# GpSimd's scatter loop written out, waits inside its indirect DMAs, and eleven small indirect DMAs ahead of it

### What does this kernel compute?

```python
m = relu(h_E @ W1_w.T + W1_b)
m = relu(m @ W2_w.T + W2_b)
m = m @ W3_w.T + W3_b
dh = segment_sum(m, src, num_segments=6250) / 30.0
h = layernorm(x + dh, ln1_g, ln1_b)
dh2 = relu(h @ d1_w.T + d1_b) @ d2_w.T + d2_b
out = layernorm(x + layernorm(h + dh2, ln2_g, ln2_b))   # the last one without gain and bias
```

### Which lines change?

GpSimd's loop over blocks becomes 391 written-out blocks, so every wait is a comparison with a constant; the empty instruction before each indirect DMA is dropped, so the wait before it can become a part of the DMA instruction. Ahead of the first scatter GpSimd fills a source and an index tile and issues six plain indirect writes to tables of their own (rows of 128, 32 or 256 elements, 32 to 128 of them), waits, four accumulating ones, waits, one gather, and waits.

```diff
+PROBES = ((128, 128, False), (64, 128, False), (127, 128, False), (32, 128, False), (128, 32, False),
+          (128, 256, False))
...
+            nc.gpsimd.memset(probe_src[:], 0.0).then_inc(pool_step, 1)
+            nc.gpsimd.iota(probe_i[:], [[0, 1]], base=0, channel_multiplier=1).then_inc(pool_step, 1)
+            pool.wait_ge(pool_step, 4)
+            for k, (n, w, add) in enumerate(PROBES):
+                pool.indirect_dma_start(
+                    probe_tab[k], bass.IndirectOffsetOnAxis(ap=probe_i[0:n, 0:1], axis=0),
+                    probe_src[0:n].rearrange("p a b -> p (a b)")[:, 0:w], None).then_inc(probed, 16)
+            pool.wait_ge(probed, 16 * len(PROBES))
+            for k in range(4):
+                n, w, add = PROBES[k]
+                pool.indirect_dma_start(
+                    probe_tab[k], bass.IndirectOffsetOnAxis(ap=probe_i[0:n, 0:1], axis=0),
+                    probe_src[0:n].rearrange("p a b -> p (a b)")[:, 0:w], None,
+                    compute_op=ALU.add).then_inc(probe_added, 16)
+            pool.wait_ge(probe_added, 64)
+            pool.indirect_dma_start(probe_src[:, 0], None, probe_tab[0],
+                                    bass.IndirectOffsetOnAxis(ap=probe_i[:, 0:1], axis=0)).then_inc(probe_gathered, 16)
+            pool.wait_ge(probe_gathered, 16)
...
             def scatter(s):
                 after(pool, sums_ready, s)
                 after(pool, rows_chosen, s)
-                for t in range(TPB if s.base is not None else min(TPB, TILES - s.n * TPB)):
-                    if s.base is None:
-                        wait_for_table(s.n * TPB + t)
-                    else:
-                        after(pool, scattered[t], s.ahead(-1), 16)
-                    table = tables[TABLE_ORDER[t] if s.base is not None else table_of(s.n * TPB + t)]
-                    apart(pool)
+                for t in range(min(TPB, TILES - s.n * TPB)):
+                    wait_for_table(s.n * TPB + t)
                     pool.indirect_dma_start(
-                        table, bass.IndirectOffsetOnAxis(ap=dest[s.slot][:, t:t + 1], axis=0),
+                        tables[table_of(s.n * TPB + t)], bass.IndirectOffsetOnAxis(ap=dest[s.slot][:, t:t + 1], axis=0),
                         sums[s.slot][:, t, :], None, compute_op=ALU.add).then_inc(scattered[t][s.slot], 16)
 
-            for s in steps(pool, BLOCKS, SLOTS, BODY, SLOTS, TILES // TPB):
-                if s.ahead(SLOTS).exists(BLOCKS):
-                    scatter(s.ahead(SLOTS))
+            for n in range(BLOCKS):
+                scatter(Step(None, n, SLOTS))
```

More of the change, by code:

```diff
@@ L150, in build @@
         tables = [nc.dram_tensor(f"node_sums{t}", (ROWS, H), F32, kind="Internal").ap() for t in range(TABLES)]
+        probe_tab = [nc.dram_tensor(f"probe_tab{k}", (P, w), F32, kind="Internal").ap()
+                     for k, (n, w, add) in enumerate(PROBES)]
         rows_ps = ps("rows_ps", [P, TPB, P])
@@ L165, in build @@
         trash = sb("trash", [P, 1])
+        probe_i = sb("probe_i", [P, 1], I32)
+        probe_src = sb("probe_src", [P, 2, P])
         ones3 = sb("ones3", [3, P], BF16)
@@ L241, in build @@
         pe_const = sem("pe_const")
+        probed = sem("probed")
+        probe_added = sem("probe_added")
+        probe_gathered = sem("probe_gathered")
         edges_in = sems("edges_in", SLOTS)
@@ L436, in table_of @@
                 return FIRST_TABLES[tile] if tile < len(FIRST_TABLES) else TABLE_ORDER[tile % TPB]
+            nc.gpsimd.memset(probe_src[:], 0.0).then_inc(pool_step, 1)
[16 more added lines that the diff above has]
+            pool.wait_ge(probe_gathered, 16)
+            users = {}
             def wait_for_table(tile):
-                before = [i for i in range(tile) if table_of(i) == table_of(tile)]
-                if before:
-                    after(pool, scattered[before[-1] % TPB], Step(None, before[-1] // TPB, SLOTS), 16)
-                else:
-                    pool.wait_ge(tables_zeroed[table_of(tile)], 16 * ZERO_DMAS[table_of(tile)])
+                table = table_of(tile)
+                if table in users:
+                    before = users[table]
+                    after(pool, scattered[before % TPB], Step(None, before // TPB, SLOTS), 16)
+                else:
+                    pool.wait_ge(tables_zeroed[table], 16 * ZERO_DMAS[table])
+                users[table] = tile
             def scatter(s):
```

### What does the profiler show before the change?

The page is one execution under the profiler, slowest core; times in us unless marked ns, Lnnn a source line. Parts: engine busy times, 40 slices in busy tenths (PEclk is TensorE's granted clock), DMA queues, the critical chain, the costliest instruction groups (busy, mean ns, idle before and its releaser), DMA issues.

```text
span 3111.5 us, 45801 instructions
## 1 busy us (share of the span) xinstructions
PE 2278.0 (73%) x12069; PEld 1458.5 (47%) x12069; DVE 1582.2 (51%) x8325; ACT 844.5 (27%) x1428; POOL 2518.2 (81%) x1642
## 2 busy tenths in 40 slices
PE   6777777777777777777777777777777777777387
PEld 3544444444444444444444444444444444544265
DVE  5545454455454545444544454545454544544496
ACT  2222222222222222222222222222222222222167
POOL 4888888888888888888888888888888888888773
PEclk8888888888888888888888888888888888888699
DMA  9666666666666666666666666666666665666540
GB/s 294 117 111 103 103 110 103 110 104 109 104 109 110 103 109 105 103 110 103 110 103 110 103 110 109 104 103 110 109 104 103 110 110 97 117 103 136 104 133 34
DMA packets 294921, 345.48 MB, mean 111 GB/s; under 512 B 32883, under 2 KB 233078, under 8 KB 294262
## 3 DMA queue, kind: packets, MB, share of 16 engines
q0 software_dynamic: 225072, 102.53, 36.9%
q1 hardware_dynamic: 69702, 241.62, 24.1%
HBM read 224.02 MB, written 120.00 MB: 111 GB/s over the span
## 4 chain that ended last, share of the span: by engine, by line
DMA 46%; POOL 33%; issue 16%; DVE 3%; PE 1%; POOLq 1%; ACT 0%; SPq 0%; DVEq 0%; ACTq 0%
DMA node_sums<-sums,dest 45%; POOL node_sums L456 33%; DVE y L854 1%; DVE stats L829 1%; DMA edge_in<-edges_t 0%; POOLq L133 0%; PE h_ps L690 0%; DVE mean_var L839 0%; PE h_ps L681 0%; DVE dh_x L848 0%; ACT normed L550 0%; DMA node_sums<-x_sb 0%; DVE sums L870 0%; DVE scaled L863 0%; DVE count_now L847 0%
## 5 line engine op out<-in xcount | busy, mean ns | idle before, releaser
L456 POOL DMA_INDIRECT node_sums<-sums,dest x1563 | 2425.9, 1552 | 510.3 <-issue 353.3
L600 PE MATMUL h_ps<-edge_in,weights_sb 128*128 128x512 f32 x1564 | 976.9, 759 | 22.9 <-DMA edge_in<-edges_t 22.9
L592 PE MATMUL rows_ps<-ident,ids_now 128*128 128x128 f32 x1564 | 300.5, 325 | 724.0 <-DVE same L769 722.6
L487 ACT ACTIVATE h<-h_ps,weights_sb 128x512 f32<-128x512 f32 x391 | 268.7, 687 | 1691.8 <-PE h_ps L600 1691.8
L780 DVE TENSOR_SCALAR dest_f<-rank,trash 128x4 f32<-128x4 f32 x391 | 97.4, 249 | 1195.5 <-DMA node_sums<-sums,dest 1195.3
L592 PEld LDWEIGHTS rows_ps<-ident,ids_now 128*128 128x128 f32 x1564 | 197.2, 161 | 745.8 <-issue 723.9
L600 PEld LDWEIGHTS h_ps<-edge_in,weights_sb 128*128 128x128 f32 x1564 | 345.1, 244 | 295.0 <-issue 270.9
L612 PE MATMUL h_ps<-weights_sb,h 128*128 128x128 f32 x3128 | 469.8, 294 | 0.0
L769 DVE SCALAR_TENSOR_TENSOR same<-rows_ps,ids_now,not_before 128x128 fp32r<-128x128 f32 x1564 | 455.7, 347 | 7.5 <-PE rows_ps L592 2.6
L612 PEld LDWEIGHTS h_ps<-weights_sb,h 128*128 128x128 f32 x3128 | 395.3, 198 | 107.7 <-issue 107.7
L789 DVE TENSOR_SCALAR hot_p<-iota,ids_now 128x128 bf16<-128x128 bf16 x1564 | 428.6, 299 | 0.0
(11 more groups left out here) (79 smaller groups left out, 942.4 us busy)
## 6 DMA issues: line engine op xcount, KB each, us to landing
edge_in<-edges_t SPq DMA_DIRECT2D x391, 512.0 KB, 3.6
node_sums<-sums,dest POOLq DMA_INDIRECT x1563, 3.4
tab_in<-node_sums SPq DMA_DIRECT2D x52, 256.0 KB, 3.5
node_sums<-x_sb SPq DMA_DIRECT2D x4, 1728.0 KB, 16.3
node_sums<-x_sb SPq DMA_DIRECT2D x12, 576.0 KB, 3.7
out<-normed SPq DMA_DIRECT2D x13, 256.0 KB, 2.0
x_sb<-x SPq DMA_DIRECT2D x6, 512.0 KB, 4.4
src_sb<-src_cols SPq DMA_DIRECT2D x1, 766.0 KB, 23.3
```

The lines of the kernel that those rows point to most:

```text
L456: pool.indirect_dma_start(table, bass.IndirectOffsetOnAxis(ap=dest[s.slot][:, t:t + 1], axis=0), sums[s.slot][:, t, :], None, compute_op=A ...
L487: nc.scalar.activation(h1[s.slot % 2][:], h1_ps[s.slot % 2][:], ACT.Relu, bias=b1_sb[:, 0:1]).then_inc(h1_ready[s.slot], 1)
L592: mm = nc.tensor.transpose(rows_ps[:, t, :], ids_now[s.slot][:, 0, t:t + 1].to_broadcast([P, P]), ident[:])
L600: mm = nc.tensor.matmul(h1_ps[s.slot % 2][:], w1_sb[:, k, :], edge_in[s.slot][:, k, :], start=(k == 0), stop=(k == KC - 1))
```

### How long did it take before?

| | before |
|---|---|
| time, median of 3 runs | 3116.51 us (3111.23 to 3118.04) |
| span of the profiled execution, first to last instruction | 3111.5 us |
| GpSimd busy | 2518.2 us (81%) |
| TensorE matmuls busy | 2278.0 us (73%) |
| VectorE busy | 1582.2 us (51%) |
| mean granted TensorE clock | 0.854 of full speed |
| DMA traffic | 345.48 MB, 111 GB/s |

### What was predicted before the run?

GpSimd's 1563 scatters, one every 1.85 us, were taken to set the pace, with no saving expected. 3116.5 plus about 7 us from a first scatter 3 to 10 us later gave 3123 us, range 3020 to 3140.

### What happened to the run time?

Run time went up by 0.88%.

| | before | after |
|---|---|---|
| median time | 3116.33 us (3111.23 to 3118.04) | 3142.30 us (3141.71 to 3144.52) |
| ratio, 95% interval | | 1.0088 [1.0074, 1.0102] |
| span of the profiled execution | 3111.5 us | 3140.6 us |
| first scatter begins | 26.48 us | 45.55 us |
| 31st scatter begins | 93.81 us | 111.54 us |

The change made the kernel 26 us slower. The two traces show it in two parts. Up to the 31st scatter the changed kernel falls back by 111.54 - 93.81 = 17.7 us. Over the 1532 steps from there to the last it falls back by another (2968.20 - 111.54) - (2938.32 - 93.81) = 12.2 us, which is 7.9 ns a step, spread evenly.

What follows compares the result with a forecast made beforehand.

Steps and rivals of the forecast that it cites:

- the late start: Before the first scatter: the eleven small DMAs outlast the idle time to 26.48 us, so it comes 3 to 10 us later.
- The saving: In GpSimd's steady stretch: it can only come from the 1.55 us of work or 0.30 us gap; neither was expected to shrink.
- the 0.30 us gap: Between two scatters on GpSimd: the engine's own turn-round between indirect DMAs, expected to stay at 0.30 us.
- The rival: Before each scatter: removing the no-op shortens the gap by 0.1 us, giving back 156 us; faster by over 0.2% had 0.34.
- The sign: In GpSimd's queue: the next block's register step is done at 1018.31, with 1.6 us of issue remaining before the following scatter.
- The change leaves the 1.55 as it is.: Each of GpSimd's 1563 scatters keeps its 1.55 us of work, within a step of 1.85 us.
- three groups in a row: Ahead of the first scatter: five steps and a landing, three steps and a landing, a landing, ending near 29 or 36 us.
- A landing: The end of each group of small DMAs: 3.4 us from the profile, or 5.7 us in the busy starting stretch.
- the scatter's own step of 1.85 us: Issue of the small DMAs on GpSimd: each step counted as 1.85 us, a scatter's 1.55 of work and 0.30 of gap.

Runs made afterwards that it cites:

- the shifted tiles: The kernel before with the small writes' declarations, memset, iota and the wait for both, but no small DMA: 3116.39 us, ratio 1.0001.

### Why was the prediction wrong?

The main cause of the slowdown is the eleven small indirect DMAs, and nothing else in the change. Put alone into the old kernel they made it 3145.6 us against 3116.2; the written-out loop with its waits inside the DMA instructions, without them, took 3115.8. The loss of 26 us has two parts: a late start, and about 8 ns on every later scatter, 12 us in all. The 31st scatter began at 111.54 us, and at 95.85 to 97.59 in four kernels that issue no plain write: 14 to 16 us later (17.7 against the traced execution of the kernel before, which is a quick one). The forecast was slower by 7 us, to 3123 us, all of it from the late start. The direction was right for the reason given; the size of the start was too small, the longer scatters were not in the sum, and the measured 3142.3 us lay above the range, which ended at 3140.

- *The saving. Right.* The prediction said that the 0.30 us gap between two scatters is the engine's own turn-round and stays when the loop, its register arithmetic and the empty instruction go. It is 0.30 us after the change as well, so none of these three was in it; what makes up the 0.30 was not measured. With the loop written out and no small DMAs the time is 3115.8 us, and putting the empty instruction back leaves it at 3115.8. The rival, a shorter gap and about 2967 us, found no support. The sign could be read beforehand: the queue did its register step 0.2 us after the running scatter had begun, so what was taken out of the queue had long been hidden.

- *"The change leaves the 1.55 as it is." Wrong, and worth 12 us.* The median scatter took 1554 ns for 1547, and 1563 of them stand one behind the other. The prediction treated the DMA's issue time as fixed by its own shape. Not the wait inside the instruction (1546 ns with it), not the written-out loop (1546 ns), not the shifted tiles (1546 ns), but the small DMAs do it: six plain writes ahead give 1554 ns, a single one 1559 ns and 20.7 us, a single one even behind the last scatter 1560 ns and 19.2 us. One more accumulating DMA of the scatters' own shape leaves 1547 ns. So what does it is a DMA that differs from the scatters; which of its differences counts (plain and not accumulating, fewer packets, a table of its own) was not separated.

- *The late start: mechanism right, size wrong.* The prediction let the small DMAs run as three groups in a row, each ending with its landing, and the first scatter behind them. That was the right picture, and the first scatter did come later. The forecast was 3 to 10 us, and it was 19.1 (26.48 to 45.55), of which 17.7 were left at the 31st scatter. Two terms were mis-sized. A landing was put at 3.4 to 5.7 us; the last plain write took 13.1 us and the last accumulating one 7.7 (34.50 to 42.2). And the accumulating DMA of 127 rows held GpSimd for 4.71 us against 1.62 for 128 rows, where all had been put at the scatter's own step of 1.85 us. With only the six plain writes and their wait the first scatter came at 29.09 us, bound by its sums and not by them; the rest of the delay belongs to the four accumulating DMAs and the gather.

  The plain writes fell into the stretch in which the tables are being zeroed. The trace of the kernel before already showed how full it is: 398 GB/s from 4 to 26 us, against 107 in the steady stretch (busy time of each engine, then granted clock, busy share of the DMA engines, and GB/s).

```profile
4.00:26.00 22.00, 15.74 (x59) 8.96 (x59) 11.51 (x66) 3.85 (x6) 0.00 (x0) 0.92 1.00 398
200.00:1000.00 800.00, 595.28 (x3130) 376.79 (x3130) 393.68 (x2157) 201.97 (x324) 668.42 (x433) 0.85 0.62 107
```

  One plain write of 128 rows alone landed after 7.2 us in that stretch and after 2.3 us between steady scatters. The rest goes with the 127 rows, as far as the trace of the kernel after tells: the two plain writes ahead of that one landed after 7.5 and 7.3 us, it and the three behind it after 11.1 to 13.1. In the accumulating group the other traffic had gone (19 GB/s from 33 to 42.3 us), yet GpSimd's queue moved 2120 packets in that time, with only the DMAs of 64, 127 and 32 rows under way, where a scatter of 128 rows moves 144:

```profile
q0 software_dynamic: 2120, 0.11, 19.6%
```

  That the 127 rows make this part of the delay is read from the trace; no run leaves them out and keeps the others.

- *What stays open: why a plain write changes the scatters.* With three plain writes between the scatters their duration changed from 1555 to 1547 ns at the first write and to 1550 at the third, so an executing write moves the level. That it was 1555 ns before the first, and that a write behind the last scatter is enough, says that either something is kept from one execution to the next or that the write's presence in the program counts; the runs do not tell these two apart.

### What carries over to other kernels?

Where one engine issues a long paced series, look at the exact duration of one issue, minimum and median, and not only at gaps: some 8 ns on each of 1563 indirect DMAs are 12 us, and the page's 1.55 us hides them. Waits and empty instructions in GpSimd's queue cost nothing here, where the engine is the bottleneck and its queue is ahead, and writing the loop out to remove them gained nothing (3115.8 us with the empty instruction and without it, 3116.2 us before). A measuring probe is not free just because it stands in idle time: price its landing in that stretch's own traffic (7.2 us at the start, 2.3 us in the steady stretch, for the same write), and take it out of the kernel that is to be timed, the end of the program included (3134.3 us with one write there).

### What did the runs show of the hardware that was not expected?

- Issue times on GpSimd by shape, in the changed kernel: the first plain write, of 128 rows of 512 bytes, took 1.21 us (0.99 between steady scatters), 64 rows 0.91, 127 rows 2.55, and 32 rows 0.87. Accumulating, the same took 1.62, 1.45, 4.71 and 1.33. One row fewer than 128 costs two to three times as much here. The Trainium skill, "DMA: Bandwidth & Descriptors", section "Why a DMA increments its semaphore by 16 and not by 1", says that a transfer is split over the largest number of engines up to 16 that divides its rows, so that 127 rows go to one, but that some direct copies are split over 16 all the same. In this trace too 127 is the odd one (4.71 us for 1.62), with, by estimate, most of the 2120 packets that GpSimd's queue moved from 33 to 42.3 us, where a scatter has 144; how many engines took part is not shown.
- The duration of a scatter stands at narrow levels that hold for hundreds of microseconds, with medians of 1546 or 1547 ns, 1550, 1553 to 1555, and 1559 or 1560. The first two scatters after the first write between them took 1.57 us before the new level was reached:

```profile
769.04 0.99 POOL L473 DMA_INDIRECT probe_tab<-probe_src,probe_i  x1 [0.30 <-issue]
770.34 1.57 POOL L467 DMA_INDIRECT node_sums<-sums,dest  x1 [0.30 <-issue]
772.21 1.57 POOL L467 DMA_INDIRECT node_sums<-sums,dest  x1 [0.30 <-issue]
774.09 1.56 POOL L467 DMA_INDIRECT node_sums<-sums,dest  x1 [0.30 <-DMA node_sums<-sums,dest]
```

- A delay of the first scatter of a few microseconds is made up: with the extra accumulating DMA it began at 30.17 us instead of 26.48, and the time did not change (3116.5 us).
